# Where the inverted 32x32 blocks are put into the full inverse: by masked products on GpSimd, or by copies on ScalarE

## The chip, the cores and the metric

The kernel runs on one core of a Trainium2 chip. The core has TensorE for matrix products (PE in the profile, its weight loads PEld), VectorE (DVE), ScalarE (ACT), GpSimd (POOL), and queues that start DMA transfers (SP). The metric is the device time of one execution in microseconds (us), lower is better. Before and after are compared by the median of several runs.

## The reference, cut to what matters

A layer norm feeds a gated delta-rule attention (16 key heads, 2 value heads to each, 4 sequences of 1024 tokens) and a feed-forward network; their product is added to the input.

```python
qkv = conv4(x @ W_qkv.T); z = x @ W_z.T           # q, k: 16 heads x 128; v: 16 x 2 x 128
kk = kk / max(norm(kk), 1e-12)
def step(state, inp):                              # one token after the other
    q_t, k_t, v_t, b_t, d_t = inp
    Sk = einsum('bhi,bhipj->bhpj', k_t, state)
    delta = (v_t - Sk) * b_t[..., None]
    state = state * d_t[:, :, None, :, None] + einsum('bhi,bhpj->bhipj', k_t, delta)
    return state, einsum('bhi,bhipj->bhpj', q_t, state)
out = rmsnorm(o) * norm_w * silu(z);  s = out @ W_out.T
return x + s * silu(ffn(layernorm(x)))
```

## The kernel before, in words

The kernel does the recurrence in chunks of 128 tokens. A **stage** is one key head and 512 tokens: 4 chunks times 2 value heads, 8 units. There are 16 x 8 = 128 stages, in a loop over heads and, inside it, a loop whose body holds two stages (one for each half `f` of the doubled buffers). Within a chunk, the tokens' influence on each other is a triangular 128x128 matrix, and its inverse is needed: `inv[f]`, one 128x128 matrix for each of the 8 units.

The inverse is built in levels. Up to blocks of 32x32 all units are handled at once in compact tiles `u_c` and `t_c` (128 partitions x 8 units x 32 columns; the four diagonal blocks of a unit lie under each other on the partitions, `t_c` is the transpose of `u_c`). The steps `("lv", 0)` to `("lv", 7)` are those small levels: TensorE multiplies 32x32 blocks, VectorE writes `w_c` after the even ones (L1139), and after the odd ones ScalarE copies the result to `t_c` (L1004) and VectorE transposes that to `u_c` (L1144). After `("lv", 7)` both hold the inverted 32x32 blocks. The step `("place",)` puts them where they belong: the four diagonal blocks of `inv[f]`, and the two diagonal blocks of `t_half`, which `("lv", 10)` reads. It does so on GpSimd with two products (L773, L777): `u_c` repeated four times, times `where`, which is 1 on the block that belongs to a partition and 0 elsewhere. So it writes the zeros of the other blocks too, each time. The steps `("lv", 8)` to `("lv", 11)` join the blocks to 64x64 and 128x128: W5, TU5, W6, U6 in the code.

All of this is the *front* of the next stage (`a = b + 1`). Around it the *scan* of the present stage `b` goes chunk by chunk: `("b1", c)` multiplies keys and queries by the state (L901), VectorE makes `rhs` (L1173) and ScalarE `o_in` (L1029); `("b2", c)` multiplies by the inverse (L910) and ScalarE copies the result to `delta` (L1035); `("b3", c)` multiplies by `delta` (L918, L921), VectorE updates `state` (L1183) and makes `o` (L1189), and ScalarE sums the squares of `o` (L1043). Projections of the stage after next (`("proj", x)`, L809 on TensorE, copied by ScalarE in L966, L969 and L972) and convolution taps on VectorE (L1089) fill in between.

There is one list of steps, `round_steps()`, and every engine walks through that same list, doing its own part of each step. So the place of a step in the list is its place in the queue of each engine, and within an engine nothing overtakes. The engines are tied to each other by semaphores only. `placed` counts the two writes of the placing step; TensorE waits for it before L882 and before the L910 of the stage that uses the inverse, ScalarE before L1008, which overwrites a block that the placing had zeroed.

Of the kernel before, what the change touches and what calls it, by code (L numbers as in the profile page):

```python
# [20 lines left out]
ALU = mybir.AluOpType  # L21
ACT = mybir.ActivationFunctionType
# [35 lines left out]
def round_steps():  # L58


    return [
        (("split",), 0), (("decay",), 2), (("z",), 0), (("switch",), 0), (("proj", K_), 2), (("lv", 0), 1),
        (("b1", 0), 0), (("lv", 1), 1), (("b2", 0), 0), (("lv", 2), 1), (("b3", 0), 0), (("lv", 3), 1),
        (("vtr", 1), 1), (("b1", 1), 0), (("vtr", 0), 1), (("lv", 4), 1), (("tap", K_, 2), 2), (("b2", 1), 0),
        (("kdec",), 0), (("tap", K_, 1), 2), (("lv", 5), 1), (("place",), 1), (("exp", 0), 2), (("b3", 1), 0),
        (("lv", 6), 1), (("b1", 2), 0), (("zsplit",), 0), (("lv", 7), 1), (("b2", 2), 0), (("proj", V0_), 2),
        (("tap", K_, 0), 2), (("b3", 2), 0), (("lv", 8), 1), (("b1", 3), 0), (("tap", V0_, 2), 2),
        (("tap", V0_, 1), 2), (("tap", V0_, 0), 2), (("stats",), 1), (("ktr",), 2), (("b2", 3), 0),
        (("proj", V1_), 2), (("lv", 9), 1), (("b3", 3), 0), (("tap", V1_, 2), 2), (("lv", 10), 1), (("proj", Q_), 2),
        (("on",), 0), (("tap", Q_, 2), 2), (("exp", 1), 2), (("kback",), 2), (("tap", Q_, 1), 2),  # L70
        (("tap", Q_, 0), 2), (("oT",), 0), (("tap", V1_, 1), 2), (("lv", 11), 1), (("kk", 0), 2), (("kk", 1), 2),
        (("qk", 0), 2), (("qk", 1), 2), (("y",), 0), (("tap", V1_, 0), 2), (("load",), 2), (("compact",), 2),
    ]
# [445 lines left out]
def attention(nc, w_kqv, w_z, conv_w, norm_w, w_out, masks, ident_c, xhi, xlo, yacc, g_dram, st_dram):  # L519
# [5 lines left out]
    with ExitStack() as ctx:  # L525
        def sb(name, shape, dt=F32):
            return ctx.enter_context(nc.sbuf_tensor(name, shape, dt))
# [27 lines left out]
        u_c = sb("u_c", [P, UNITS, BLK])  # L555
        w_c = sb("w_c", [P, UNITS, BLK])
        t_half = sb("t_half", [P, UNITS, P // 2])
        where = sb("where", [P, BLKS, BLK])
        w_half = sb("w_half", [P, UNITS, P // 2])
        inv = [sb(f"inv{f}", [P, UNITS, P]) for f in range(2)]  # L560
        sz = sb("sz", [P, VPH, SPAN])
# [77 lines left out]
        def sc(b, use):  # L639
            return BUSES * b + use  # L640
# [42 lines left out]
        def bc(ap, n, shape):  # L683
            return ap.unsqueeze(n).to_broadcast(shape)

        with nc.Block() as block:
            @block.sync
            def _(sp):
                sp.dma_start(ident[:], ident_c).then_inc(const_in, 16)
                sp.dma_start(mask[:], masks[:, 0:SMALL + 2, :]).then_inc(const_in, 16)  # L690
                sp.dma_start(where[:], masks[:, SMALL + 2:, :]).then_inc(const_in, 16)
                sp.dma_start(nw[:], norm_w).then_inc(const_in, 16)
                sp.dma_start(z_raw[:], w_z[0]).then_inc(z_in, 16)
                sp.dma_start(w_raw[:], w_kqv[0]).then_inc(w_in, 16)
                sp.dma_start(cw_raw[:], conv_w[0]).then_inc(cw_in, 16)

                def front(a, f, tok, s):
                    stage = a if isinstance(a, int) else a & (STAGES - 1)
                    at = st_dram[:, bass.ds(stage, 1), :].rearrange("q s k -> q (s k)")
                    to = st[f][:].rearrange("q k u -> q (k u)")  # L700
                    if s[0] == "stats":
                        wait(sp, st_in, 16 * a)
                        wait(sp, free["SC"][1], sc(a - 2, USE_O) + 1)
                        sp.dma_start(to[:, UNITS:], at[:, UNITS:]).then_inc(st_in, 16)
                    if s[0] != "load":
                        return
                    row = stage // HEAD_STAGES * VPH
                    wait(sp, bias_in, 16 * a)
                    wait(sp, g_in, 32 * a)
                    for i in range(2):  # L710
                        wait(sp, free["TP"][i], tp(a - 1, 1) + 1)
                    sp.dma_start(to[:, 0:UNITS], at[:, 0:UNITS]).then_inc(bias_in, 16)
                    for p in range(VPH):
                        src = g_dram[bass.ds(row + p, 1), bass.ds(tok, SPAN)].to_broadcast([P, SPAN])
                        dst = decay[:].rearrange("q (c p) t -> q p c t", p=VPH)[:, p, :, 1:P + 1]
                        sp.dma_start(dst, src.rearrange("q (c t) -> q c t", c=CPS)).then_inc(g_in, 16)

                def scan(b, f, tok, s):
                    pass

                def head_start(h, b):
                    nxt = (h + 1) & (HEADS - 1)
                    wait(sp, full["SC"][1], sc(b - 1, USE_Y) + 1)
                    sp.dma_start(wo[:], w_out[bass.ds(h, 1)].rearrange("h q p r m -> (h q) p r m"))\
                      .then_inc(wo_in, 16)
                    wait(sp, wlo_done, h + 1)
                    wait(sp, cw_done, h + 1)
                    sp.dma_start(w_raw[:], w_kqv[bass.ds(nxt, 1)].rearrange("h q r x m -> (h q) r x m"))\
                      .then_inc(w_in, 16)
                    sp.dma_start(cw_raw[:], conv_w[bass.ds(nxt, 1)].rearrange("h q x t -> (h q) x t"))\  # L730
                      .then_inc(cw_in, 16)
                    wait(sp, zlo_done, h + 1)
                    sp.dma_start(z_raw[:], w_z[bass.ds(nxt, 1)].rearrange("h q r x m -> (h q) r x m"))\
                      .then_inc(z_in, 16)

                sp.wait_ge(masked0, 4)
                run(sp, front, scan, head_start, lambda h, a, part: None)
                for loaded in (w_in, cw_in, z_in):
                    sp.wait_ge(loaded, 16 * (HEADS + 1))
                sp.wait_ge(st_in, 16 * (STAGES + 1))  # L740
                sp.wait_ge(bias_in, 16 * (STAGES + 2))
                sp.wait_ge(g_in, 32 * (STAGES + 2))

            @block.gpsimd
            def _(pool):
# [1 line left out]
                pool.memset(minus_half[:], -0.5).then_inc(masked0, 1)  # L747
                pool.memset(yacc[:], 0.0).then_inc(masked0, 1)
                pool.memset(decay[:], 0.0).then_inc(masked0, 1)
                pool.wait_ge(const_in, 64)  # L750
                pool.wait_ge(masked0, 4)

                def front(a, f, tok, s):
                    if s[0] == "decay":
# [6 lines left out]
                    elif s[0] == "ktr":  # L761
# [3 lines left out]
                        wait(pool, free["TP"][0], tp(a - 1, 0) + 1)  # L765
                        pool.tensor_tensor(krn[:], ksq2[:], minus_half[:, 0:CPS], ALU.pow)\
                            .then_inc(krn_done, 1)
                    elif s[0] == "place":

                        wait(pool, u_done, SMALL * (a + 1))  # L770
                        wait(pool, lv_free, LVUSES * a + W5)
                        wait(pool, full["SC"][1], sc(a - 2, 2 * CPS) + 1)
                        pool.tensor_tensor(inv[f][:].rearrange("q u (k t) -> q u k t", k=BLKS),  # L773
                                           bc(u_c[:], 2, [P, UNITS, BLKS, BLK]),
                                           bc(where[:], 1, [P, UNITS, BLKS, BLK]), ALU.mult).then_inc(placed, 1)
                        wait(pool, lv_full, LVUSES * (a - 1) + W6 + 1)
                        pool.tensor_tensor(t_half[:].rearrange("q u (k t) -> q u k t", k=2),  # L777
                                           bc(t_c[:], 2, [P, UNITS, 2, BLK]),
                                           bc(where[:, 0:2, :], 1, [P, UNITS, 2, BLK]), ALU.mult)\
                            .then_inc(placed, 1)  # L780

                def scan(b, f, tok, s):
                    if s[0] == "kdec":
                        wait(pool, free["TP"][0], tp(b, 0) + 1)
# [15 lines left out]
            def _(pe):  # L800
                pe.sem_inc(full["SC"][0], 2 * BUSES)
                pe.sem_inc(full["SC"][1], 2 * BUSES)
                pe.wait_ge(const_in, 64)

                def project(bank, hi, lo, x, at):
                    n = 0
# [142 lines left out]

            @block.scalar  # L950
            def _(act):
                act.wait_ge(masked0, 4)

                def front(a, f, tok, s):
                    if s[0] == "proj":
# [35 lines left out]
                    elif s[0] == "exp":  # L991
# [3 lines left out]
                        for u in range(4 * s[1], 4 * s[1] + 4):  # L995
                            ins = act.activation(decay[:, u, 1:P + 1], decay[:, u, 1:P + 1], ACT.Exp,
                                                 bias=st[f][:, BIASE, u:u + 1])
                        ins.then_inc(exp_done, 1)
                    elif s[0] == "lv":
                        n = s[1]  # L1000
                        if small(n) and n % 2:
# [2 lines left out]
                            act.activation(t_c[:], compact(n), ACT.Copy).then_inc(lv_free, 1)  # L1004
                        elif n == TU5:
                            wait(act, lv_full, LVUSES * a + n + 1)
                            wait(act, placed, 2 * (a + 1))
                            act.activation(t_half[BLOCK[1], :, BLOCK[0]], compact(n)[BLOCK[1]], ACT.Copy)  # L1008
                            for lo, hi in (BLOCK[0:2], BLOCK[2:4]):
                                ins = act.activation(inv[f][lo, :, hi], compact(n)[lo], ACT.Copy)  # L1010
# [59 lines left out]
            def _(dve):  # L1070
# [1 line left out]
                    dve.sem_inc(free["SC"][i], 2 * BUSES)  # L1072
                dve.sem_inc(kdec_done, 2)
                dve.sem_inc(s_done, CPS)
                dve.wait_ge(const_in, 64)
                dve.wait_ge(masked0, 4)

                def front(a, f, tok, s):
                    if s[0] == "tap":
# [186 lines left out]
def _layouts(x, W_qkv, W_z, W_b, W_a, conv_w, dt_bias, A_log, norm_w, W_out, gate_W, gate_s, up_W, up_s,  # L1266
# [9 lines left out]
    cwh = [np.stack([cw[kq + h], cw[h], cw[2 * kq + 2 * h], cw[2 * kq + 2 * h + 1]], 1) for h in range(HEADS)]  # L1276
    t = np.arange(P)[:, None]
    r, col = t % BLK, np.arange(BLK)[None, :]
    masks = np.zeros((P, SMALL + 2 + BLKS, BLK), np.float32)
    for lev in range(SMALL):  # L1280
        m = 1 << lev
        merged = (r // (2 * m) == col // (2 * m)) & (r // m % 2 == 1) & (col // m % 2 == 0)
        masks[:, lev] = np.where((r == col) | merged, -1.0, 0.0)
    masks[:, SMALL] = np.where((r == col) | ((col == r + 1) & (col % 2 == 1)), -1.0, 0.0)
    masks[:, SMALL + 1] = np.where(r == col, -1.0, 0.0)
    masks[np.arange(P), SMALL + 2 + np.arange(P) // BLK] = 1.0
    sel = np.zeros((P, P), np.float32)
    sel[P - 1] = 1
    reset = np.ones((NV, TOK), np.float32)
# [42 lines left out]
```

## Time and profile before

| | |
|---|---|
| runs before | 6685.95 us median of 3 (6675.26 to 6704.5) |
| profiled execution: its own time | 6672.68 us |
| profiled execution: span of the profile | 6670.9 us |
| PE / PEld busy | 5524.5 us (83%) / 4280.5 us (64%) |
| DVE busy | 4326.8 us (65%) |
| ACT busy | 3017.8 us (45%) |
| POOL busy | 1326.8 us (20%) |
| mean granted TensorE clock | 0.965 |

The chain of work that ended last could be followed back only over the last few DMA transfers of the final stage of the program, under 2% of the span, so it does not say what orders the 128 stages. For that the instructions of one stage are read in order of time. A time stamp is in microseconds from the span's start; a number in square brackets is how long the engine sat idle just before the instruction and who ended that.

### The profile page before, as it was taken

To read this page: it belongs to the slowest core of one execution; us is meant where nothing else is said; L and a number is where in the kernel's file an instruction comes from. 1 tells how busy PE (TensorE), PEld (TensorE's weight loads), DVE (VectorE), ACT (ScalarE), POOL (GpSimd) and SP (SyncE) were. 2 spreads that over 40 slices of the span, in tenths; PEclk is the share of its full clock that TensorE was granted. 3 is DMA by queue.
4 is the path that set the end of the run, shared out by engine and by line. 5 is a ranking of instruction groups with operands and counts; after the bars stand their busy time and mean duration, and the time that the engine had idled before them with its cause. 6 is when DMAs were issued, how large, how long until landed. Compare 5 with 4: busy or idle time off the path is not lost. (4 is left out here: it accounts for less than half of the span.)

```text
span 6670.9 us, 254035 instructions
## 1 busy us (share of the span) xinstructions
PE 5524.5 (83%) x100940; PEld 4280.5 (64%) x100940; DVE 4326.8 (65%) x8448; ACT 3017.8 (45%) x9285; POOL 1326.8 (20%) x1046
## 2 busy tenths in 40 slices
PE   4399878888888888888888888888888888888885
PEld 1278766666666666666666666666666666666664
DVE  6633366666666666666666666766666666666666
ACT  2133344444444444444444544444444444444443
POOL 0000012222222222222222222222222222222221
PEclk7699989999999999999999999999999999999998
DMA  1100000000000000000000000000000000000002
GB/s 44 42 9 6 19 22 16 19 16 22 16 19 16 22 13 16 23 16 19 16 23 16 19 16 22 16 19 16 22 13 15 23 16 19 16 23 16 19 16 83
DMA packets 198331, 136.57 MB, mean 20 GB/s; under 512 B 46497, under 2 KB 180385, under 8 KB 196769
## 3 DMA queue, kind: packets, MB, share of 16 engines
q1 hardware_dynamic: 195040, 115.73, 6.3%
q8 instruction: 918, 15.04, 0.9%
q10 hardware_dynamic: 2176, 4.19, 0.2%
q14 instruction: 197, 1.61, 0.1%
HBM read 108.35 MB, written 11.53 MB: 18 GB/s over the span
## 5 line engine op out<-in xcount | busy, mean ns | idle before, releaser
L1089 DVE SCALAR_TENSOR_TENSOR conv<-raw,cw,conv 128x512 f32<-128x512 f32 x1170 | 869.9, 744 | 20.0 <-ACT conv L972 6.2
L901 PE MATMUL SC<-state,kq 128*128 128x256 f32 x2048 | 580.6, 406 | 151.8 <-DVE o L1189 98.6
L773 POOL TENSOR_TENSOR inv<-u_c,where 128x1024 f32<-128x1024 f32 x129 | 311.2, 2413 | 1837.5 <-DVE u_c L1144 1822.0
L1043 ACT ACTIVATE o_squares<-o 128x128 f32<-128x128 f32 x1024 | 308.1, 301 | 607.0 <-DVE o L1189 607.0
L1183 DVE SCALAR_TENSOR_TENSOR state<-state,st,SC 128x128 f32<-128x128 f32 x1024 | 310.4, 345 | 405.6 <-PE SC L921 405.2
L758 POOL TENSOR_SCALAR_AFFINE_SELECT decay<-decay 128x1024 f32<-128x1024 f32 x130 | 144.4, 1111 | 1934.0 <-DMA decay<-g_rows 1934.0
L1022 ACT ACTIVATE sz<-SC 128x512 f32<-128x512 f32 x256 | 151.4, 598 | 824.7 <-PE SC L809 822.7
L1144 DVE STREAM_TRANSPOSE u_c<-t_c 128x256 f32<-128x256 f32 x516 | 229.7, 445 | 437.2 <-ACT t_c L1004 431.6
L865 PE MATMUL LV<-t_c,off_c 32*32 32x32 f32 x33024 | 420.1, 196 | 107.6 <-issue 92.1
L809 PE MATMUL PJ<-xhi,w_hi 128*128 (+1 forms) x1040 | 454.5, 437 | 61.0 <-DVE w_lo L1222 61.0
L865 PEld LDWEIGHTS LV<-t_c,off_c 32*32 32x32 f32 x33024 | 352.8, 107 | 224.6 <-issue 188.9
L869 PEld LDWEIGHTS LV<-w_c,u_c 32*32 32x32 f32 x33024 | 354.0, 107 | 222.2 <-issue 188.7
L901 PEld LDWEIGHTS SC<-state,kq 128*128 128x128 f32 x2048 | 348.6, 193 | 228.0 <-DVE state L1183 109.2
L869 PE MATMUL LV<-w_c,u_c 32*32 32x32 f32 x33024 | 425.0, 196 | 83.5 <-issue 78.6
L1029 ACT ACTIVATE o_in<-SC,st 128x128 f32<-128x128 f32 x1024 | 319.6, 364 | 331.4 <-PE SC L901 304.5
L937 PE MATMUL SC<-o,wo 128*128 128x512 f32 x1024 | 460.3, 592 | 0.0
L910 PE MATMUL SC<-rhs,inv 128*128 128x128 f32 x2048 | 357.6, 298 | 76.9 <-issue 41.7
L918 PE MATMUL SC<-delta,kdec 128*128 128x128 f32 x2048 | 364.4, 297 | 62.8 <-issue 43.7
L809 PE MATMUL PJ<-xhi,w_lo 128*128 (+1 forms) x1040 | 415.6, 400 | 0.0
L809 PE MATMUL PJ<-xlo,w_hi 128*128 (+1 forms) x1040 | 414.0, 398 | 0.0
L1139 DVE TENSOR_TENSOR w_c<-LV,mask 128x256 f32<-128x256 f32 x516 | 217.7, 422 | 287.8 <-PE LV L865 287.7
L1173 DVE SCALAR_TENSOR_TENSOR rhs<-SC,st,val 128x128 f32<-128x128 f32 x1024 | 309.0, 343 | 99.4 <-PE SC L901 87.6
(168 smaller groups left out, 12719.8 us busy)
## 6 DMA issues: line engine op xcount, KB each, us to landing
decay<-g_rows SPq DMA_DIRECT2D x260, 256.0 KB, 4.2
w_raw<-in_w_kqv SPq DMA_DIRECT2D x17, 512.0 KB, 4.4
z_raw<-in_w_z SPq DMA_DIRECT2D x17, 256.0 KB, 3.7
ffn_gate<-fg SPq DMA_DIRECT2D x8, 512.0 KB, 3.1
wo<-in_w_out SPq DMA_DIRECT2D x16, 256.0 KB, 2.7
xb<-in_xT SPq DMA_DIRECT2D x8, 512.0 KB, 5.2
gb<-ffn_gate SPq DMA_DIRECT2D x8, 512.0 KB, 6.1
out<-gb ACTq DMA_DIRECT2D x8, 512.0 KB, 3.1
```

The source lines that it names most:

```text
L773: pool.tensor_tensor(inv[f][:].rearrange("q u (k t) -> q u k t", k=BLKS), bc(u_c[:], 2, [P, UNITS, BLKS, BLK]), bc(where[:], 1, [P, UNITS, ...
L809: mm = pe.matmul(bank[:], w[:, par, x, :], src[:, par, at], start=n == 0, stop=n == 5)
L865: mm = pe.matmul(to[blk, u, :], off_c[blk, u, :], t_c[blk, u, :], start=True, stop=True)
L869: mm = pe.matmul(to[blk, u, :], u_c[blk, u, :], w_c[blk, u, :], start=True, stop=True)
L901: pe.matmul(SC[k][:, 0:2 * P], kq[f][:, c, k, :], state[:].rearrange("q p j -> q (p j)"), start=True, stop=True).then_inc(full["SC"][k], 1)
L910: mm = pe.matmul(SC[1][:, (2 + p) * P:(3 + p) * P], inv[f][:, 2 * c + p, :], rhs[:, p, :], start=True, stop=True)
L918: pe.matmul(SC[0][:, p * P:(p + 1) * P], kdec[:, c, p, :], delta[:, p, :], start=True, stop=True)
L937: mm = pe.matmul(SC[par][:], wo[:, p, par, :], og[:, p, :], start=p == 0, stop=p == 1)
L1029: ins = act.activation(o_in[:, p, :], SC[1][:, p * P:(p + 1) * P], ACT.Identity, scale=st[f][:, EG, 2 * c + p:2 * c + p + 1])
L1089: dve.scalar_tensor_tensor(out=to, in0=frm, scalar=cw[:, x, tap:tap + 1], in1=to, op0=ALU.mult, op1=ALU.add)\
L1173: ins = dve.scalar_tensor_tensor(out=rhs[:, p, :], in0=SC[0][:, p * P:(p + 1) * P], scalar=st[f][:, NEGEGP, 2 * c + p:2 * c + p + 1], in1= ...
L1183: ins = dve.scalar_tensor_tensor(out=state[:, p, :], in0=state[:, p, :], scalar=st[f][:, EGC, 2 * c + p:2 * c + p + 1], in1=SC[0][:, p * P ...
```

## The change

The placing step moves from GpSimd to ScalarE and from behind `("lv", 5)` to behind `("lv", 7)` in the list. It becomes six copies of one 32-partition block each: four from `u_c` onto the diagonal blocks of `inv[f]`, two from `t_c` onto those of `t_half`. The blocks off the diagonal are zeroed once, at the start of the attention part, by three memsets on GpSimd; the blocks that later levels write are overwritten each time, the others stay zero. `where` and its transfer go, and with it the wait of ScalarE for `placed` in front of L1008.

```diff
@@ round_steps
-        (("kdec",), 0), (("tap", K_, 1), 2), (("lv", 5), 1), (("place",), 1), (("exp", 0), 2), (("b3", 1), 0),
-        (("lv", 6), 1), (("b1", 2), 0), (("zsplit",), 0), (("lv", 7), 1), (("b2", 2), 0), (("proj", V0_), 2),
+        (("kdec",), 0), (("tap", K_, 1), 2), (("lv", 5), 1), (("exp", 0), 2), (("b3", 1), 0), (("lv", 6), 1),
+        (("b1", 2), 0), (("zsplit",), 0), (("lv", 7), 1), (("place",), 1), (("b2", 2), 0), (("proj", V0_), 2),
@@ sync
-                sp.dma_start(mask[:], masks[:, 0:SMALL + 2, :]).then_inc(const_in, 16)
-                sp.dma_start(where[:], masks[:, SMALL + 2:, :]).then_inc(const_in, 16)
+                sp.dma_start(mask[:], masks).then_inc(const_in, 16)
...
-                sp.wait_ge(masked0, 4)
+                sp.wait_ge(masked0, 7)
@@ gpsimd
                 pool.memset(decay[:], 0.0).then_inc(masked0, 1)
-                pool.wait_ge(const_in, 64)
-                pool.wait_ge(masked0, 4)
+                for f in range(2):
+                    pool.memset(inv[f][:], 0.0).then_inc(masked0, 1)
+                pool.memset(t_half[:], 0.0).then_inc(masked0, 1)
+                pool.wait_ge(const_in, 48)
+                pool.wait_ge(masked0, 7)
...
-                    elif s[0] == "place":
-
-                        wait(pool, u_done, SMALL * (a + 1))
-                        wait(pool, lv_free, LVUSES * a + W5)
-                        wait(pool, full["SC"][1], sc(a - 2, 2 * CPS) + 1)
-                        pool.tensor_tensor(inv[f][:].rearrange("q u (k t) -> q u k t", k=BLKS),
-                                           bc(u_c[:], 2, [P, UNITS, BLKS, BLK]),
-                                           bc(where[:], 1, [P, UNITS, BLKS, BLK]), ALU.mult).then_inc(placed, 1)
-                        wait(pool, lv_full, LVUSES * (a - 1) + W6 + 1)
-                        pool.tensor_tensor(t_half[:].rearrange("q u (k t) -> q u k t", k=2),
-                                           bc(t_c[:], 2, [P, UNITS, 2, BLK]),
-                                           bc(where[:, 0:2, :], 1, [P, UNITS, 2, BLK]), ALU.mult)\
-                            .then_inc(placed, 1)
@@ scalar
+                    elif s[0] == "place":
+
+                        wait(act, u_done, SMALL * (a + 1))
+                        wait(act, full["SC"][1], sc(a - 2, 2 * CPS) + 1)
+                        for blk in BLOCK:
+                            ins = act.activation(inv[f][blk, :, blk], u_c[blk, :, :], ACT.Copy)
+                        ins.then_inc(placed, 1)
+                        wait(act, lv_full, LVUSES * (a - 1) + W6 + 1)
+                        for blk in BLOCK[0:2]:
+                            ins = act.activation(t_half[blk, :, blk], t_c[blk, :, :], ACT.Copy)
+                        ins.then_inc(placed, 1)
...
                         elif n == TU5:
                             wait(act, lv_full, LVUSES * a + n + 1)
-                            wait(act, placed, 2 * (a + 1))
```

ScalarE's queue in the first stage of the loop's body, at the last small level. Line numbers of the changed kernel differ: L1026 is L1029 of before, L1002 is L1004, L1032 is L1035, L953, L956 and L959 are L966, L969 and L972. REGISTER_ALU and ISA rows compute or wait for semaphore values. Before:

```order
L1029 ACTIVATE o_in<-SC,st 128x128 x2
L608 REGISTER_ALU x2
L1004 ACTIVATE t_c<-LV 128x256
L608 REGISTER_ALU
L1035 ACTIVATE delta<-SC 128x256
L966 ACTIVATE raw<-zero 128x3
L608 REGISTER_ALU
L969 ACTIVATE raw<-PJ 128x512
L972 ACTIVATE conv<-PJ,cw 128x512
```

And with the change:

```order
L1026 ACTIVATE o_in<-SC,st 128x128 x2
L607 REGISTER_ALU x2
L1002 ACTIVATE t_c<-LV 128x256
L607 REGISTER_ALU x2
L991 ACTIVATE inv<-u_c 32x8x32 x4
L607 ISA
L995 ACTIVATE t_half<-t_c 32x8x32 x2
L607 REGISTER_ALU
L1032 ACTIVATE delta<-SC 128x256
L953 ACTIVATE raw<-zero 128x3
```

Six activations, and the wait for the transpose that makes `u_c`, now stand between the copy to `t_c` and the copy to `delta`. On GpSimd, in the same body, the rows from `kdec` to `orn` were:

```order
L787 TENSOR_TENSOR kdec<-key,st 128x1024
L608 REGISTER_ALU
L608 ISA
L773 TENSOR_TENSOR inv<-u_c,where 128x1024
L608 REGISTER_ALU
L777 TENSOR_TENSOR t_half<-t_c,where 128x512
L608 REGISTER_ALU
L763 TENSOR_SCALAR ksq<-ksq 128x4
```

And with the change (L774 is L787 of before, L764 is L763):

```order
L774 TENSOR_TENSOR kdec<-key,st 128x1024
L607 REGISTER_ALU
L764 TENSOR_SCALAR ksq<-ksq 128x4
L607 ISA
L767 TENSOR_TENSOR krn<-ksq,minus_half 128x4
```

The two products are gone and nothing takes their place. The instructions of TensorE and VectorE and their order are the same in both kernels.

## Rows read from the trace of the kernel before

**Rows 1.** Source view of L773: count, durations, first and last start.

```profile
L773 POOL TENSOR_TENSOR inv<-u_c,where x129: 2394/2408/2768, 873.5 to 6591.9; 128x1024 f32<-128x1024 f32 x129
```

**Rows 2.** Timeline of ACT, one stage: start us, duration us, engine, line.

```profile
3105.12 0.38 ACT L1004 ACTIVATE t_c<-LV 128x256 f32<-128x256 f32 x1
3105.80 0.38 ACT L1035 ACTIVATE delta<-SC 128x256 f32<-128x256 f32 x1 [0.29 <-PE SC L910]
...
3109.22 0.31 ACT L1043 ACTIVATE o_squares<-o 128x128 f32<-128x128 f32 x1 [0.61 <-DVE o L1189]
```

**Rows 3.** Timeline of DVE, the same stage and a little ahead of it.

```profile
3102.13 0.60 DVE L1183 SCALAR_TENSOR_TENSOR state<-state,st,SC 128x128 f32<-128x128 f32 x2 [0.25 <-PE SC L921]
...
3105.54 0.45 DVE L1144 STREAM_TRANSPOSE u_c<-t_c 128x256 f32<-128x256 f32 x1 [1.01 <-ACT t_c L1004]
...
3108.17 0.61 DVE L1183 SCALAR_TENSOR_TENSOR state<-state,st,SC 128x128 f32<-128x128 f32 x2 [1.55 <-PE SC L921]
3108.69 0.41 DVE L1189 TENSOR_TENSOR o<-o_in,SC 128x256 f32<-128x256 f32 x1
```

**Rows 4.** Timeline of PE, the same stage.

```profile
3105.08 0.68 PE L910 MATMUL SC<-rhs,inv 128*128 128x128 f32 x4
...
3106.76 0.39 PE L809 MATMUL PJ<-xhi,w_lo 128*128 x1
3106.99 0.60 PE L918 MATMUL SC<-delta,kdec 128*128 128x128 f32 x4
...
3109.25 1.10 PE L901 MATMUL SC<-state,kq 128*128 128x256 f32 x4 [0.58 <-DVE o L1189]
```

**Rows 5.** Timeline of POOL, the same stage.

```profile
3106.42 2.42 POOL L773 TENSOR_TENSOR inv<-u_c,where 128x1024 f32<-128x1024 f32 x1 [12.14 <-DVE u_c L1144]
3108.80 1.27 POOL L777 TENSOR_TENSOR t_half<-t_c,where 128x512 f32<-128x512 f32 x1
```

**Rows 6.** Timeline of ACT, three 32-partition copies behind each other in another stage.

```profile
3024.82 0.37 ACT L1008 ACTIVATE t_half<-LV 32x256 f32<-32x256 f32 x1
3025.21 0.76 ACT L1010 ACTIVATE inv<-LV 32x256 f32<-32x256 f32 x2
```

**Rows 7.** Timeline of ACT, a full-height copy with another instruction behind it.

```profile
3101.02 0.38 ACT L1004 ACTIVATE t_c<-LV 128x256 f32<-128x256 f32 x1 [0.39 <-PE LV L869]
3101.30 1.27 ACT L996 ACTIVATE decay<-decay,st 128x128 f32<-128x128 f32 x4
```

**Rows 8.** Groups by line, whole span: busy us, mean ns, idle before.

```profile
L969 ACT ACTIVATE raw<-PJ 128x512 f32<-128x512 f32 x520 | 310.7, 597 | 16.9
...
L1054 ACT ACTIVATE z_hi<-z_raw 128x512 fp32r<-128x512 f32 x17 | 10.7, 627 | 12.3 <-POOL decay L749 12.3
```

**Rows 9.** Source view of L749: count, durations, first and last start.

```profile
L749 POOL MEMSET decay<- x1: 982/982/982, 828.4 to 828.4; 128x1056 f32 x1
```

**Rows 10.** Waits of PE, 900 to 6500 us: total us, times, longest us.

```profile
PE SC L929 <- DVE o L1195: 152.3, 125, 1.3
PE LV L882 <- ACT inv L1010: 129.7, 125, 1.0
PE SC L901 <- DVE o L1189: 95.8, 174, 0.6
PE LV L865 <- issue: 88.7, 83, 1.7
PE LV L869 <- issue: 76.7, 106, 1.5
...
PE SC L910 <- issue: 40.7, 125, 0.3
```

**Rows 11.** Timeline of PE, at a long and at a shorter gap.

```profile
3046.62 2.07 PE L901 MATMUL SC<-state,kq 128*128 128x256 f32 x4 [3.07 <-DVE sz L1164]
3048.63 1.08 PE L869 MATMUL LV<-w_c,u_c 32*32 32x32 f32 x64
...
3005.33 0.27 PE L869 MATMUL LV<-w_c,u_c 32*32 32x32 f32 x9 [1.45 <-issue]
```

**Rows 12.** Windows around those gaps: busy us, then granted clock, DMA share, GB/s.

```profile
3047.00:3048.00 1.00, 1.00 (x3) 0.79 (x3) 0.49 (x2) 0.00 (x0) 0.00 (x0) 0.50 0.44 123
...
2995.00:3010.00 15.00, 12.63 (x401) 10.10 (x399) 9.35 (x23) 7.14 (x19) 2.95 (x2) 1.00 0.15 36
```

More of the change, by code:

```diff
@@ L557, in attention @@
         t_half = sb("t_half", [P, UNITS, P // 2])
-        where = sb("where", [P, BLKS, BLK])
         w_half = sb("w_half", [P, UNITS, P // 2])
@@ L802, in _ @@
                 pe.sem_inc(full["SC"][1], 2 * BUSES)
-                pe.wait_ge(const_in, 64)
+                pe.wait_ge(const_in, 48)
                 def project(bank, hi, lo, x, at):
@@ L951, in _ @@
             def _(act):
-                act.wait_ge(masked0, 4)
+                act.wait_ge(masked0, 7)
                 def front(a, f, tok, s):
@@ L1074, in _ @@
                 dve.sem_inc(s_done, CPS)
-                dve.wait_ge(const_in, 64)
-                dve.wait_ge(masked0, 4)
+                dve.wait_ge(const_in, 48)
+                dve.wait_ge(masked0, 7)
                 def front(a, f, tok, s):
@@ L1278, in _layouts @@
     r, col = t % BLK, np.arange(BLK)[None, :]
-    masks = np.zeros((P, SMALL + 2 + BLKS, BLK), np.float32)
+    masks = np.zeros((P, SMALL + 2, BLK), np.float32)
     for lev in range(SMALL):
@@ L1285, in _layouts @@
     masks[:, SMALL + 1] = np.where(r == col, -1.0, 0.0)
-    masks[np.arange(P), SMALL + 2 + np.arange(P) // BLK] = 1.0
     sel = np.zeros((P, P), np.float32)
```

## The prediction, made before the changed kernel was run

> **What bounds the kernel now.** The last chain of waits covers only the end of the program, so I read the profile in this order: the source view of the placing product for the period of a stage, then the timelines of the four engines around it in one stage, then the waits of TensorE.
>
> The product L773 runs 129 times between 873.5 and 6591.9 us, so a stage takes (6591.9 - 873.5) / 128 = 44.7 us [rows 1]. TensorE's waits within those stages are short and regular: 1.2 us a stage for `o` scaled by its norm (152.3 / 125), 1.0 us for ScalarE's copies into `inv` (129.7 / 125), and some for `o` of a chunk [rows 10]. All three are handovers in the scan or in the inverse and each is released by a result made from a product that TensorE has issued just before. The kernel is thus bound neither by one engine nor by throughput, but by a chain that runs through TensorE's queue in order and over ScalarE and VectorE and back. GpSimd's two products stand nowhere in that chain: GpSimd had been idle for 12.14 us ahead of L773 [rows 5], and no wait of TensorE for them is among its larger ones [rows 10].
>
> **The place of the change.** I take the stage of rows 2 to 5. ScalarE copies `t_c` at 3105.12 and is done at 3105.50; VectorE's transpose to `u_c` goes from 3105.54 to 3105.99 [rows 2, 3]. TensorE issues L910 of chunk 2 at 3105.08, ScalarE copies its result to `delta` from 3105.80 to 3106.18, and L918, which needs `delta`, starts at 3106.99, because six projection products (L809, the last at 3106.76) stand in front of it [rows 2, 4]. So `delta` may come 3106.99 - 3106.18 = 0.81 us later, less the handover (below, 0.15), or 0.66 us, before anything moves. That is the whole cover of the change.
>
> **What is removed.** From GpSimd: 2.42 + 1.27 = 3.69 us a stage [rows 5]. What follows in its queue is the norm of the keys and of `o`, and it waits for ScalarE's sums, not for GpSimd. Worth 0. ScalarE's wait for `placed` in front of L1008: the products end at 3110.07 in this stage [rows 5], and ScalarE comes to L1008 only after the next chunk. Worth 0. The small transfer of `where` at the start: 0.
>
> **What is added on ScalarE.** The new step stands ahead of the copy to `delta`.
> - The wait for `u_c`: it is ready at 3105.99. The handover from VectorE to ScalarE is 0.12 us (`o` ends at 3108.69 + 0.41 = 3109.10, L1043 starts at 3109.22) [rows 2, 3]. The copies start at 3106.11.
> - The price of a copy. The nearest rows are L1008 and the two L1010: the same 32 partitions x 256 elements, the same strided destination. They start at 3024.82 and 3025.21 and the pair takes 0.76 [rows 6], so each takes 0.38 to 0.39 us start to start, with no overlap. Those read PSUM; the new ones read SBUF. At 512 elements a copy from SBUF took 627 ns and one from PSUM 597 [rows 8], so I add 0.03: 0.42 us. Lower bound: a full-height copy let the next instruction start after 0.28 us (3101.02 to 3101.30) [rows 7]. I take 0.42, since rows 6 have the new copies' shape, and a change of partitions from one to the next as these will have.
> - Six copies: 6 x 0.42 = 2.52 us, done at 3108.63 (lower bound 6 x 0.28 = 1.68, at 3107.79). The second wait, for a product of the stage before, is long over.
> - `delta` then goes from 3108.63 to 3109.01, 2.83 us later than before. Handover to TensorE 0.15 us (as from `o`'s end at 3109.10 to L901 at 3109.25) [rows 3, 4]. L918 starts at 3109.16 in place of 3106.99: **2.17 us late** (lower bound 1.33).
>
> The Trainium skill (ScalarE: Activation LUTs, "What ACT_TABLE_LOAD costs") has an activation with immediate scale and bias at 186 ns + 0.833 ns an element, and back-to-back activations overlapping by about 93 ns, which would be 0.31 us a copy start to start. By that, as an estimate, L918 would be 1.5 us late and the kernel some 85 us less slow than forecast here. The 32-partition rows show the duration (0.37 to 0.39) but not the overlap, and the row decides.
>
> **Who is late next.** Behind L918 on TensorE stand L921, the 32 products of level 8, and L901 of chunk 3. L901 waits 0.58 us for `o`, which VectorE makes from L921's result after having been idle for 1.55 us [rows 3, 4]: late by the same 2.17. So are L910 of chunk 3, `delta`, `o`, its norm and the 1.2 us wait of L929; and on the side of the inverse the TU5 products, ScalarE's copies and the 1.0 us wait of L882 [rows 10]. I find no wait behind L918 that is ended by something which is not itself behind L918. ScalarE's own load is no bound: 2.5 us more in a stage of 44.7, at 45% busy; its projection copies (3 instructions, some 1.5 us) fit in before L1043, which moves to 3111.4. So all 2.17 us go into the stage.
>
> **What is added at the start.** Three memsets: 1056 elements took 0.98 us [rows 9], so 2 x 0.95 + 0.48 = 2.4 us, ahead of ScalarE's first instruction.
>
> **Sum.** 129 x 2.17 + 2.4 = 280 + 2.4 = 282 us. On the profiled execution's 6672.7 us that is 6955 us. The three runs shown have a median 13 us above it, so I put the time at 6960. With the lower bound 1.33: 172 + 2.4, 6847 us. Upper bound: if ScalarE took `u_c` over as late as GpSimd did (3105.99 to 3106.42, 0.43 us [rows 3, 5]), 0.31 more a stage: 6995, or 7008 with the 13 us.
>
> **Rivals.**
> - *TensorE's supply of instructions catches up during the new wait.* TensorE sat idle for "issue" in 0.33 us ahead of each L910 of one chunk (40.7 / 125), and some 1.3 us a stage in levels L865 and L869 ((88.7 + 76.7) / 125) [rows 10]. The gap at L910 lies behind the new wait; if it closes, 41 us come back: 6914. The others lie in the first third of the stage, long behind the next projections, so I do not expect them to move; if all went, 206 us would come back and 6749 would be left. 12% for the first, inside the main range; 2% for more.
> - *The clock falls in the new gap.* TensorE would now be idle from 3107.15 to 3109.16, 2.0 us. After a gap of 3.07 us the granted clock was 0.50, which is 1.2 GHz, and L901 took 2.07 in place of 1.10 us, 0.97 more; with a gap of 1.45 us it stayed at 1.00, 2.4 GHz [rows 4, 11, 12]. The new gap is between the two. If the clock fell every time, I estimate that 0.97 and a third of it for the smaller products around, 1.3 us a stage more: 6955 + 168 = 7123; in half of the stages 7039. 12% for the two together. The Trainium skill (TensorE: Matmul & The Clock Gate, "What's actually happening") holds that the clock depends on how busy the engine was of late, which agrees with rows 11 and 12 but does not place 2.0 us.
> - *No change: the delay is hidden.* That needs the placing to be done within the 0.66 us of cover, or a later slack of 2.2 us in every stage. Six copies at even 0.28 us are 1.68. 3%, at 6675 to 6690.
> - *Faster: VectorE is freed from GpSimd.* If GpSimd's products slow VectorE at their common memory, 3.69 us a stage without them would let VectorE's instructions there run faster. Under them VectorE works without a break only from 3108.17 to the end of L777 at 3110.07, 1.9 us [rows 3, 5], which is less than the delay of 2.17; it decides only from the point where it gives back more than is left of that delay. With half of the 1.9 us back in each stage and the delay hidden it would be 6672 - 129 x 0.95 = 6550. Against it: the same pair L1183 took 0.60 us without GpSimd (3102.13) and 0.61 under L773 (3108.17) [rows 3, 5]. 3%. The Trainium skill (GPSIMD Engine Reference, "Key points") says that GpSimd shares its SBUF interfaces with VectorE, with contention where VectorE has two SBUF inputs; L1183 reads one of its two tensors from PSUM, so that row does not test the rule fully.
>
> **Chances and range.** Full delay of 1.33 to 2.5 us a stage: 68%, 6847 to 7008. With the closed issue gap 80%, in the same range. The clock rival is above it, the hidden and the faster ones far below. The range is 6850 to 7035: it takes in the bounds of the copy's price and part of the clock's case. About 0.5% (33 us) is what a measurement of this kernel can tell from no change. Faster by more than that: 3%; within it: 4%; slower by more: 93%.
>
> **What would show it.** In the profile after: the new copies 0.42 us apart, the first 0.6 us behind the end of `t_c`'s copy; `delta` of chunk 2 some 3.5 us behind the start of that copy instead of 0.68; a new wait of TensorE, L918 for `delta`, of about 2.0 us, 128 times, near 260 us in all; VectorE's idle time ahead of L1183 of that chunk from 1.55 to about 3.7 us; POOL busy down by some 475 us and ACT busy up by some 290 to 325; the stage's period from 44.7 to about 46.9 us. The prediction is wrong if the copies overlap (near 0.3 apart), if the clock in mid-stage falls under 1.00, if TensorE's other waits shrink as the new one grows, or if VectorE's instructions get shorter.

## The result: 7.35% slower, nearly two fifths of it by a clock that falls

| | before | after |
|---|---|---|
| median | 6685.9 us (6675.26 to 6704.5, 4 runs) | 7177.06 us (7173.36 to 7189.24, 4 runs) |
| ratio, 95% interval | 1 | 1.0735 [1.0707, 1.0762] |
| span of the profile | 6670.9 us | 7177.7 us |
| mean granted TensorE clock | 0.965 | 0.929 |

The forecast was 6960 us with a range up to 7035. The sign was right, the size was not: 506.8 us were added to the span where the sum had 282.

The profile's page after the change, parts 1 and 2 (busy us, share of the span, instructions; busy tenths in 40 slices):

```profile
PE 5805.1 (81%) x100940; PEld 4462.6 (62%) x100940; DVE 4328.7 (60%) x8448; ACT 3354.2 (47%) x10059; POOL 812.4 (11%) x791
...
PEclk7799899999999998999999999999999999999998
```

ScalarE has 336 us more (forecast 290 to 325), GpSimd 514 less (forecast 475), VectorE the same within 2 us. But TensorE is busy for 281 us more with the same number of instructions. This the forecast did not have.

The new wait first. ScalarE in one stage of the changed kernel, in order of time (compare [rows 2]; lines L1002, L1032 are L1004, L1035 of before):

```profile
2998.80 0.38 ACT L1002 ACTIVATE t_c<-LV 128x256 f32<-128x256 f32 x1
2999.70 1.70 ACT L991 ACTIVATE inv<-u_c 32x256 f32<-32x256 f32 x4 [0.51 <-DVE u_c L1141]
3001.42 0.84 ACT L995 ACTIVATE t_half<-t_c 32x256 f32<-32x256 f32 x2
3002.29 0.38 ACT L1032 ACTIVATE delta<-SC 128x256 f32<-128x256 f32 x1
```

Four copies take 1.70 us and two 0.84, so 0.42 each; `delta` starts 3.49 us behind the start of `t_c`, where it stood at 0.68. TensorE in the same stage (compare [rows 4]; L796, L905, L888, L897 are L809, L918, L901, L910):

```profile
3000.44 0.40 PE L796 MATMUL PJ<-xhi,w_lo 128*128 x1
3002.72 0.71 PE L905 MATMUL SC<-delta,kdec 128*128 128x128 f32 x4 [1.88 <-ACT delta L1032]
...
3005.09 2.04 PE L888 MATMUL SC<-state,kq 128*128 128x256 f32 x4 [0.58 <-DVE o L1186]
...
3007.90 1.20 PE L897 MATMUL SC<-rhs,inv 128*128 128x128 f32 x4
...
3010.17 0.63 PE L796 MATMUL PJ<-xhi,w_hi 128*128 x1
...
3012.07 0.71 PE L905 MATMUL SC<-delta,kdec 128*128 128x128 f32 x4
```

L905 starts 3.92 us behind `t_c` instead of 1.87: the wait is the one forecast. What comes behind it is not. L888 takes 2.04 us where it took 1.10, L897 1.20 for 0.68, a projection product 0.63 for 0.39. The stage before it in the same trace had the same gap and kept its speed:

```profile
2957.10 0.71 PE L905 MATMUL SC<-delta,kdec 128*128 128x128 f32 x4 [1.96 <-ACT delta L1032]
...
2959.47 1.10 PE L888 MATMUL SC<-state,kq 128*128 128x256 f32 x4 [0.59 <-DVE o L1186]
...
2963.97 0.71 PE L905 MATMUL SC<-delta,kdec 128*128 128x128 f32 x4
```

From L905 of chunk 2 to L905 of chunk 3 it is 6.87 us there and 9.35 in the stretched stage. Windows of the changed kernel in both stages (busy us by engine, then the granted clock, the DMA share, GB/s) show what differs:

```profile
3001.00:3002.00 1.00, 0.00 (x0) 0.00 (x0) 0.00 (x0) 0.96 (x3) 0.00 (x0) 1.00 0.00 0
3003.00:3004.00 1.00, 1.00 (x20) 0.88 (x21) 0.00 (x0) 1.00 (x2) 0.00 (x0) 1.00 0.00 0
3006.00:3007.00 1.00, 1.00 (x4) 0.64 (x3) 0.68 (x3) 0.00 (x0) 0.00 (x0) 0.50 0.00 0
3008.00:3009.00 1.00, 1.00 (x5) 1.00 (x6) 0.96 (x2) 0.98 (x8) 0.00 (x0) 0.50 0.00 0
...
2959.00:2960.00 1.00, 0.54 (x3) 0.51 (x4) 0.96 (x3) 0.57 (x4) 0.00 (x0) 1.00 0.00 0
2962.00:2963.00 1.00, 1.00 (x6) 0.79 (x5) 0.96 (x2) 0.53 (x4) 0.55 (x1) 1.00 0.00 0
```

The clock is 1.00 (2.4 GHz) in the gap and just behind it, and 0.50 (1.2 GHz) some 3 us later, when TensorE is at work again. The gap is in the row of 3001: TensorE does nothing, and ScalarE is busy with the copies.

The waits of TensorE over the stages (total us, times, longest), with the new one on top:

```profile
PE SC L905 <- ACT delta L1032: 239.1, 124, 2.5
PE SC L916 <- DVE o L1192: 148.9, 123, 1.2
PE LV L869 <- ACT inv L1007: 128.2, 123, 1.0
```

It is 1.93 us each time, and the two old waits below did not shrink ([rows 10] had 1.2 and 1.0): nothing absorbed it.

**The account.** I took the start of L918 (L905) in each of a stage's four chunks from the timelines, for 124 of the 128 stages before and 127 after, and averaged the distances. The last column counts the stages in which the distance from chunk 2 to 3 is over 0.8 us longer than in the shortest.

| us | chunk 0 to 1 | 1 to 2 | 2 to 3 | 3 to next stage | sum | stretched |
|---|---|---|---|---|---|---|
| before | 7.18 | 6.71 | 6.77 | 24.00 | 44.66 | 0 of 124 |
| after | 7.18 | 8.96 | 8.37 | 24.10 | 48.61 | 95 of 127 |

The stage grew by 3.95 us: 2.25 up to L905 of chunk 2, of which the wait is 2.1; 1.60 between chunks 2 and 3, where nothing was changed; 0.10 in the rest. That is the loss: the first L905 starts 0.5 us later than the first L918 did (903.5 for 903.0 us), so the memsets at the start are no more than that; the last one starts 499 us later (7098.4 for 6599.2); and the end of the program behind it, in which the output is moved by DMA and TensorE is done, took 7.6 us longer in this execution.

That the 1.60 us are the clock's can be read directly. In all 128 stages of the changed kernel the mean granted clock from chunk 2 to chunk 3 was 0.79 or less in the 95 stretched ones and 1.00 in the other 33. The 33 took 6.87 us, 0.1 more than before; in 74 of the 95 the clock's mean was under 0.66 and the distance 9.1 us. So about 1.5 of the 1.60 us, some 190 us in all, go with the low clock, and 13 us do not.

### The profile page after: what moved, and what is told of

Its sections match the earlier page's. It is cut to its first block and busy times, and to the rows that moved or that the text cites. A ratio compares the mean times of both kernels' runs of the same rounds, so it can differ in the third digit from the quotient of the medians.

```text
span 7177.7 us, 253912 instructions
## 1 busy us (share of the span) xinstructions
PE 5805.1 (81%) x100940; PEld 4462.6 (62%) x100940; DVE 4328.7 (60%) x8448; ACT 3354.2 (47%) x10059; POOL 812.4 (11%) x791
## 5 line engine op out<-in xcount | busy, mean ns | idle before, releaser
L888 PE MATMUL SC<-state,kq 128*128 128x256 f32 x2048 | 673.8, 458 | 125.3 <-DVE o L1186 69.1
L905 PE MATMUL SC<-delta,kdec 128*128 128x128 f32 x2048 | 382.3, 307 | 311.3 <-ACT delta L1032 246.6
L796 PE MATMUL PJ<-xhi,w_hi 128*128 (+1 forms) x1040 | 480.2, 462 | 63.5 <-DVE w_lo L1219 63.5
L888 PEld LDWEIGHTS SC<-state,kq 128*128 128x128 f32 x2048 | 397.5, 218 | 213.9 <-DVE sz L1161 64.3
L852 PE MATMUL LV<-t_c,off_c 32*32 32x32 f32 x33024 | 422.5, 195 | 129.3 <-issue 113.5
L905 PEld LDWEIGHTS SC<-delta,kdec 128*128 128x128 f32 x2048 | 278.9, 194 | 394.6 <-ACT delta L1032 302.2
L1026 ACT ACTIVATE o_in<-SC,st 128x128 f32<-128x128 f32 x1024 | 319.7, 364 | 431.4 <-PE SC L888 386.4
L852 PEld LDWEIGHTS LV<-t_c,off_c 32*32 32x32 f32 x33024 | 353.0, 106 | 247.8 <-issue 212.3
L856 PEld LDWEIGHTS LV<-w_c,u_c 32*32 32x32 f32 x33024 | 355.9, 108 | 229.0 <-issue 195.6
L856 PE MATMUL LV<-w_c,u_c 32*32 32x32 f32 x33024 | 426.9, 196 | 87.3 <-issue 82.3
L897 PE MATMUL SC<-rhs,inv 128*128 128x128 f32 x2048 | 398.8, 323 | 44.2 <-ACT o_in L1026 16.6
L796 PE MATMUL PJ<-xlo,w_hi 128*128 (+1 forms) x1040 | 428.9, 412 | 0.0
L796 PE MATMUL PJ<-xhi,w_lo 128*128 (+1 forms) x1040 | 424.7, 408 | 0.0
L764 POOL TENSOR_SCALAR ksq<-ksq 128x4 f32<-128x4 f32 x130 | 46.1, 355 | 3029.3 <-ACT k_squares L964 3029.3
```

What stands on the lines that cost most here:

```text
L796: mm = pe.matmul(bank[:], w[:, par, x, :], src[:, par, at], start=n == 0, stop=n == 5)
L852: mm = pe.matmul(to[blk, u, :], off_c[blk, u, :], t_c[blk, u, :], start=True, stop=True)
L856: mm = pe.matmul(to[blk, u, :], u_c[blk, u, :], w_c[blk, u, :], start=True, stop=True)
L888: pe.matmul(SC[k][:, 0:2 * P], kq[f][:, c, k, :], state[:].rearrange("q p j -> q (p j)"), start=True, stop=True).then_inc(full["SC"][k], 1)
L897: mm = pe.matmul(SC[1][:, (2 + p) * P:(3 + p) * P], inv[f][:, 2 * c + p, :], rhs[:, p, :], start=True, stop=True)
L905: pe.matmul(SC[0][:, p * P:(p + 1) * P], kdec[:, c, p, :], delta[:, p, :], start=True, stop=True)
```

## The experiments

All ratios are to runs of the kernel before on the same chip. That kernel's median was 6718.39 us beside the first four and 6709.74 us beside the others, so the ratio is to be compared, not the time. The theory was that the loss is the wait plus the clock that falls behind the gap; the rivals were that ScalarE's load, or the missing products of GpSimd, cost or hid time.

### The gap filled with work

```diff
                         wait(pe, free["PJ"][pj_bank(x)], pj(a, x))
+                        if x == V0_:
+                            project(PJ[pj_bank(x)], w_hi, w_lo, x, bass.ds(tok, SPAN))
```

> The changed kernel, with the six products of the V0 projection issued twice into the same bank, so that TensorE has some 1.4 us more work in the very place where it now waits for delta. The result is the same. Theory (the new wait of 2.1 us a stage is paid once, and a clock that falls after the idle gap costs the rest): the product that needs delta starts as late as in the changed kernel (3.9 to 4.0 us behind the start of the copy to t_c), the idle gap shrinks from about 1.9 to 0.5 us, the clock stays up behind it in nearly all stages (below 10 of 128 with a stretched chunk, against 95), and the kernel is faster although it does more: 6672.7 + 2.4 + 129 x 2.08 = 6943 us, up to 6970. Rival (the rest comes from the load on ScalarE or the shared memory, not from the idle gap): no gain, 7150 to 7200 us, or slower by the added work.

Measured: 7079.41 us, ratio 1.0556 [1.0522, 1.059]. With 780 products more than the changed kernel it is faster by 1.7%, ratio to ratio. The stretched stages fell from 95 of 127 to 8 of 128, and from chunk 2 to 3 it took 6.91 us for 8.37; from 1 to 2 it stayed at 8.99. So the clock's part is gone and the wait's part is not, which falls with the theory. The forecast of 6943 to 6970 was still too low, and the waits of TensorE in this kernel say where the rest went:

```profile
PE LV L854 <- issue: 150.6, 155, 1.8
...
PE SC L796 <- issue: 126.3, 77, 2.9
PE SC L890 <- DVE o L1188: 86.4, 152, 0.6
PE SC L907 <- ACT delta L1034: 55.3, 78, 1.1
```

The wait for `delta` is down to 0.71 us in 78 places, but a wait for "issue" of up to 2.9 us ahead of the z projection (L796 into SC), which was 12.6 us in all before the change, is now 126.3. From chunk 3 to the next stage it took 25.33 us for 24.10, from chunk 0 to 1 6.56 for 7.18. Six instructions more in each pass moved the places at which TensorE waits for its own instructions. It shows in the time, but why it moved was not tested.

### Four, five, six copies ahead of delta

Four ahead (the two into `t_half` become a step `place2` behind `b2`; for five, only the second of them):

```diff
-        (("b1", 2), 0), (("zsplit",), 0), (("lv", 7), 1), (("place",), 1), (("b2", 2), 0), (("proj", V0_), 2),
+        (("b1", 2), 0), (("zsplit",), 0), (("lv", 7), 1), (("place",), 1), (("b2", 2), 0), (("place2",), 1), (("proj", V0_), 2),
```

> The changed kernel, with the two copies into t_half put behind the copy to delta; the four into the inverse stay ahead of it. Theory: the product that needs delta is late by 2.08 - 0.84 = 1.24 us a stage instead of 2.08, the idle gap is about 1.0 us, at which the clock stays up: 6672.7 + 2.4 + 129 x 1.24 = 6835 us. Rival (each us of delay costs 3.85 / 2.08 = 1.85 us whatever the gap is): 6672.7 + 2.4 + 129 x 1.24 x 1.85 = 6971 us.

> The changed kernel with five of the six copies ahead of delta and the sixth behind it. Theory: product late by 1.66 us, gap 1.45 us, between four copies (gap 1.04 us, clock down in 33 of 126 stages, ratio 1.027) and six (1.9 us, 95 of 129, ratio 1.0735): clock down in 50 to 70 stages, ratio 1.045 to 1.055. Rival (a threshold in the gap, so that five copies behave as four or as six): clock down in about 33 or about 95 stages, with a ratio of 1.037 or 1.062.

Measured: four, 6894.38 us, ratio 1.0271 [1.0237, 1.0305]; five, 6950.11 us, ratio 1.0352 [1.0333, 1.0372]; six is the changed kernel, 1.0735. The rows of the new wait, four and then five ahead:

```profile
PE SC L905 <- ACT delta L1033: 131.1, 125, 1.2
```

```profile
PE SC L905 <- ACT delta L1033: 167.1, 123, 1.6
```

That is 1.05 and 1.36 us. The distance from chunk 1 to 2 grew by 1.27, 1.57 and 2.25 us, step by step as copies were added. The stretched stages went 33 of 126, 48 of 124, 95 of 127, and the distance from chunk 2 to 3 was 7.17, 7.33 and 8.37 us. My forecast that a gap of 1.0 us would leave the clock alone was wrong (33 stages were stretched), and five copies cost less than I expected (1.035 for 1.045 to 1.055). The sixth copy costs more than the fifth by a factor of about 5 (3.8% for 0.8%): the wait grew by 0.6 us where the fifth had added 0.3, and the stretched stages doubled. Why the wait grew by more than the 0.42 us of a copy was not tested.

### Level 8 in the gap, and three products in the gap

```diff
-        (("tap", K_, 0), 2), (("b3", 2), 0), (("lv", 8), 1), (("b1", 3), 0), (("tap", V0_, 2), 2),
+        (("tap", K_, 0), 2), (("lv", 8), 1), (("b3", 2), 0), (("b1", 3), 0), (("tap", V0_, 2), 2),
```

> The changed kernel, with level 8 (32 small products, 0.69 us on TensorE) ahead of b3 of chunk 2 instead of behind it: no instruction added, the same six copies ahead of delta. Theory: the wait for delta ends when it did, 3.9 to 4.0 us behind the start of the copy to t_c; the idle gap shrinks from 1.9 to about 1.2 us, so the clock falls in 30 to 45% of the stages rather than in 74%; from chunk 2 to chunk 3 7.2 to 7.4 us in place of 8.37; ratio to the kernel before about 1.050 to 1.060. Rival (the clock follows the delay, not the gap, or is not the cause): 1.07 as the changed kernel.

```diff
                         wait(pe, free["PJ"][pj_bank(x)], pj(a, x))
+                        if x == V0_:
+                            for i in range(3):
+                                pe.matmul(PJ[pj_bank(x)][:], w_hi[:, i % 2, x, :], xhi[:, i % 2, bass.ds(tok, SPAN)],
+                                          start=True, stop=True)
```

> The changed kernel, with three more products ahead of the V0 projection in the same bank (overwritten by it), 0.7 us of work on TensorE in the gap and half as many added instructions as in the busy-gap kernel. Theory: gap 1.2 us, clock down in 30 to 45% of the stages, ratio 1.050 to 1.060 if the waits for instructions stay where they were in the changed kernel; as much more as those waits grow. Rival (added products lengthen the stage by their own time): 1.0735 + 129 x 0.7 / 6690 = 1.087.

Measured: level in the gap 7099.49 us, ratio 1.0587 [1.0563, 1.061]; three products 7086.64 us, 1.0552 [1.053, 1.0574]. Both keep the wait's end (chunk 1 to 2: 8.91 and 8.87 us) and shorten the idle gap:

```profile
PE SC L905 <- ACT delta L1032: 157.0, 121, 1.5
```

```profile
PE SC L909 <- ACT delta L1036: 159.7, 120, 1.8
```

1.30 and 1.33 us for 1.93. The stretched stages are 64 of 126 and 53 of 128, and from chunk 2 to 3 it is 7.77 and 7.38 us for 8.37. The first of the two is the cleanest of all: no instruction was added or taken, one step stands a place further up, the delay of `delta` is the same, and 1.4% of the time is back. Level 8 in its new place did not shorten the chain by itself: the stages that were not stretched took 6.88 us from chunk 2 to 3, as in the changed kernel (6.87). The kernel was hit harder than I expected all the same: 51% of its stages were stretched, where I had said 30 to 45%, and 7.77 us is above the 7.2 to 7.4. The three products, with a gap as long, gave 41%; so the length of the gap is not all that counts, and what else does was not tested. With three products the stage's last part is again longer (24.89 us), by waits for instructions.

### The delay alone, in the kernel before

```diff
+                        if c == 2:
+                            wait(act, u_done, SMALL * (b + 2))
+                            for i in range(6):
+                                act.activation(spare[BLOCK[i % 4], i // 4, :, :], still[BLOCK[i % 4], :, :], ACT.Copy)
+                            wait(act, full["SC"][1], sc(b, 2 + 2 * c) + 1)
                         act.activation(delta[:].rearrange("q p j -> q (p j)"), SC[1][:, 2 * P:4 * P], ACT.Copy)\
```

> The kernel before, with both products left on GpSimd, and ahead of ScalarE's copy to delta of chunk 2 a wait for u_c and six 32-partition copies of zeros into a spare tile that nothing reads. Nothing else of the change is in it. Theory (the place in ScalarE's queue is all of the loss): the product that needs delta is late by 2.1 us, the idle gap ahead of it is 1.9 us, the clock falls behind it in some 90 of 128 stages, ratio to the kernel before 1.065 to 1.080, as the change (1.0735). Rival (GpSimd's products or the memsets matter too, in either direction): outside of that, for instance 1.09 or more if GpSimd's products cost VectorE time that the change had given back.

Measured: 7159.46 us, ratio 1.0661 [1.0623, 1.0699]. Chunk 1 to 2 took 8.80 us and 2 to 3 8.35, 93 of 124 stages were stretched. With both products still on GpSimd, and none of the new placing, nearly all of the loss is there. The ratios are 0.7% apart, a little more than the two intervals explain. But the kernels' own medians are 0.25% apart (7159.46 and 7177.06), and their stages 48.5 and 48.6 us; the rest of the 0.7% is the kernel before, 6709.74 us beside this run and 6685.9 beside the change. Whether GpSimd's products or the placing account for anything of it can't be told at this size.

### The copies behind delta, and in idle spots

```diff
-        (("b1", 2), 0), (("zsplit",), 0), (("lv", 7), 1), (("place",), 1), (("b2", 2), 0), (("proj", V0_), 2),
+        (("b1", 2), 0), (("zsplit",), 0), (("lv", 7), 1), (("b2", 2), 0), (("place",), 1), (("proj", V0_), 2),
```

> The changed kernel, with the whole placing step behind the copy to delta (behind b2 of chunk 2 instead of ahead of it). Theory: delta is not late, the copies run while TensorE projects; ScalarE then comes to the copies of the V0 projection and the squares 1.5 us later, so that o_in of chunk 3 and the product behind it are some 0.6 us late: 6672.7 + 2.4 + 129 x 0.6 = 6752 us, with the clock up as in the kernel before. Rival (ScalarE's 2.5 us more a stage cost time wherever they stand): 6672.7 + 129 x 2.5 = 6995 us or more.

Measured: 6742.24 us, ratio 1.0035 [1.0022, 1.0048]. The same six copies, one step later in the list, and 7.35% is down to 0.35%. I had forecast 0.6 us a stage, or 1.2%; the stage was 45.2 us, which is 0.6 longer than in the profile of before, but only 0.3 longer than in the kernel of the idle spots below (44.9), run beside it. No stage was stretched between chunks 2 and 3.

Split over three idle spots of ScalarE:

```diff
-        (("b1", 2), 0), (("zsplit",), 0), (("lv", 7), 1), (("place",), 1), (("b2", 2), 0), (("proj", V0_), 2),
+        (("b1", 2), 0), (("zsplit",), 0), (("lv", 7), 1), (("b2", 2), 0), (("proj", V0_), 2),
...
-        (("tap", V0_, 1), 2), (("tap", V0_, 0), 2), (("stats",), 1), (("ktr",), 2), (("b2", 3), 0),
-        (("proj", V1_), 2), (("lv", 9), 1), (("b3", 3), 0), (("tap", V1_, 2), 2), (("lv", 10), 1), (("proj", Q_), 2),
+        (("tap", V0_, 1), 2), (("tap", V0_, 0), 2), (("stats",), 1), (("ktr",), 2), (("b2", 3), 0), (("place",), 1),
+        (("proj", V1_), 2), (("lv", 9), 1), (("b3", 3), 0), (("place_high",), 1), (("tap", V1_, 2), 2), (("lv", 10), 1), (("proj", Q_), 2),
...
-        (("tap", Q_, 0), 2), (("oT",), 0), (("tap", V1_, 1), 2), (("lv", 11), 1), (("kk", 0), 2), (("kk", 1), 2),
+        (("tap", Q_, 0), 2), (("oT",), 0), (("tap", V1_, 1), 2), (("lv", 11), 1), (("place_low",), 1), (("kk", 0), 2), (("kk", 1), 2),
```

The rest of the edit gives each of the three parts its own branch on ScalarE and makes the other engines wait for three parts instead of two.

> The six copies of the changed kernel, split over three spots at which ScalarE was idle in the kernel before: the two into t_half ahead of the V1 projection's copies (idle 0.9 us), those of the upper blocks of the inverse ahead of the Q projection's (idle 1.9 us), those of the lower blocks behind the last level (idle 6.9 us). Theory: nothing on the chain is late, and only the memsets at the start are added: 6672.7 + 2.4 = 6675 us, the time of the kernel before within 0.3%. Rival (taking the products off GpSimd relieves VectorE, which the delay had hidden): faster than before by up to 129 x 0.95 = 120 us, 6550. Rival (ScalarE's load itself costs): 6700 to 7000.

Measured: 6711.29 us, ratio 0.9992 [0.9978, 1.0006]. ScalarE's timeline in this kernel shows a spot each for two copies into `inv` or `t_half`, with idle time left behind them:

```profile
3033.54 0.84 ACT L994 ACTIVATE t_half<-t_c 32x256 f32<-32x256 f32 x2
3034.59 0.20 ACT L955 ACTIVATE raw<-raw 128x3 f32<-128x3 f32 x1 [0.21 <-PE PJ L796]
...
3038.16 0.84 ACT L998 ACTIVATE inv<-u_c 32x256 f32<-32x256 f32 x2
3040.07 0.21 ACT L955 ACTIVATE raw<-raw 128x3 f32<-128x3 f32 x1 [1.06 <-PE PJ L796]
...
3044.36 0.83 ACT L1002 ACTIVATE inv<-u_c 32x256 f32<-32x256 f32 x2
3051.36 0.60 ACT L1026 ACTIVATE sz<-SC 128x512 f32<-128x512 f32 x1 [6.17 <-PE SC L796]
```

All of the change is in here: six copies on ScalarE, zeros written once, no products on GpSimd. It costs nothing and gains nothing. So neither ScalarE's load nor the relief of GpSimd counts within the 0.2% of the interval, and no version that I ran beats the kernel before by more than the measurement can tell.

## Why the prediction was wrong, point by point

- **What bounds the kernel**: right. A chain of handovers in TensorE's queue; a late `delta` was passed on in full.
- **The price of a copy**, 0.42 us by the 32-partition rows with 0.03 added for SBUF: measured 0.42 (median duration 414 ns, four in 1.70 us). The Trainium skill's overlap of back-to-back activations (ScalarE: Activation LUTs, "What ACT_TABLE_LOAD costs") would have made it 0.31. Such an overlap was there between neighbours of full height (0.28 us start to start at a duration of 0.38 [rows 7]), but not between these copies, each on another block of 32 partitions.
- **The handover and the delay**, 2.17 us: measured 2.09 in the mean over the stages (from `t_c`'s start to L905 3.96 us for 1.87), 2.05 in the stage shown.
- **Who is late next, all of it into the stage**: right for the wait. The account has 2.25 us where the sum had 2.17; where the last 0.1 to 0.2 us come from was not traced.
- **The memsets**, 2.4 us: the chain of the stages started only 0.5 us later.
- **The supply of instructions catches up** (12%): it gave nothing back. Waits for "issue" at L852 and L856 (L865 and L869 before) stayed at about 1.5 us a stage for 1.3. The gap ahead of L910 of chunk 3 did go in most stages, from 125 places to 32 (the row is below), but only where the clock fell: in the 33 stages that were not stretched it stood as before, and in the 95 stretched ones it vanished into a longer chunk. The runs with added products show that these waits can move, and cost more.

```profile
PE SC L897 <- issue: 10.4, 32, 0.3
```

- **The clock falls in the new gap** (12%): this is the step that failed, twice over. I gave it a small chance, because a gap of 1.45 us had kept the clock up [rows 11, 12], and I priced it at 1.3 us a time. It fell in 95 stages, and a fully stretched stage is some 2.2 us longer between chunks 2 and 3 (9.1 for 6.87). That is a mean of about 1.5 us for the 0 that the sum had, some 190 of the 225 us that were missing; the others are the differences of 0.1 us in the other parts of a stage and the 7 us at the program's end. The price came from one product pair behind the gap of 3.07 us; I did not count that the low clock goes on over the projection and the products behind it. One gap of 1.45 us that does no harm also says little: with four copies ahead, at 1.05 us, the clock still fell in a quarter of the stages. The Trainium skill (TensorE: Matmul & The Clock Gate, "What's actually happening") ties the clock to how busy the engine was of late; the runs agree, since the same delay with the gap half filled gave 64 or 53 stretched stages for 95, and 8 with it filled.
- **Hidden, or faster**: both refuted, by the ratio and by the idle-spot kernel.

The range ended at 7035, where the clock's rival with half of the stages stood (7039); the full one, at 7123, was left outside, and the time was above that too.

## What to carry to other kernels

Where several engines walk one list of steps, as in this kernel, an operation that is moved to an engine with idle time costs nothing or 7%, depending on which instruction stands behind it in that engine's queue. Before moving one, name the next instruction that another engine waits for, and put the moved work behind it. A new idle gap on TensorE has two prices, its own length and a slower clock for the products after it. The second was some 70% of the first here (1.5 to 1.6 us for 2.25). Between four, five and six copies it grew with the gap, and it was there already at 1 us. Moving work that exists anyway into the gap took part of it back.

## What the runs showed of the hardware

In this pair GpSimd was slowed by VectorE, and not the other way round. The clamp of the keys' norms on GpSimd (L764, 128x4 elements) took 0.71 us in the stages in which a convolution tap of VectorE was running beside it and 0.23 in those in which none was. The changed kernel has both; first a stage with the tap of 2960.76 to 2963.08, then one in which the taps had ended at 3009.16:

```profile
2960.76 2.32 DVE L1086 SCALAR_TENSOR_TENSOR conv<-raw,cw,conv 128x512 f32<-128x512 f32 x3
...
3006.84 2.32 DVE L1086 SCALAR_TENSOR_TENSOR conv<-raw,cw,conv 128x512 f32<-128x512 f32 x3
```

```profile
2962.45 0.71 POOL L764 TENSOR_SCALAR ksq<-ksq 128x4 f32<-128x4 f32 x1 [22.59 <-ACT k_squares L964]
...
3009.36 0.23 POOL L764 TENSOR_SCALAR ksq<-ksq 128x4 f32<-128x4 f32 x1 [22.67 <-ACT k_squares L964]
```

Of all 130 instances in this run, 35 had a tap beside them and took 0.54 to 0.72 us, and 95, in the stretched stages, had none and took 0.23. The stretch is not what made them short: of the 95, 44 ran at the high clock and 51 at the low one, all at 0.23 us. In the kernel before, where no stage is stretched, a tap ran beside all 130, and all but one took 0.7. The taps took the same 2.32 us either way. The Trainium skill (GPSIMD Engine Reference, "Key points") names contention where VectorE has two SBUF inputs, which a tap has; these rows agree, and they show GpSimd as the one that waits. It explains 46 of the 514 us by which GpSimd's busy time fell, and moved nothing on the chain that I could see.
